# Block attention over pixels: each unit of x but the first loaded by one DMA of 2 MB with 16 KB packets

**Trace summary.** How to read it: one execution, slowest core, us unless ns; L and a number is a source line. 1 busy time by engine, 2 the same in 40 slices (tenths; PEclk the granted TensorE clock), 3 DMA queues, 4 the chain that set the end, 5 groups by cost and what they waited for, 6 DMA issues and landing times.

```text
span 202.6 us, 5342 instructions; the slowest of 8 cores (200.6 to 202.6 us)
## 1 busy us (share of the span) xinstructions
PE 174.9 (86%) x2085; PEld 57.2 (28%) x2087; DVE 137.7 (68%) x240; ACT 77.5 (38%) x158; POOL 4.0 (2%) x19
## 2 busy tenths in 40 slices
PE   6397979999999999999999999999998898968400
PEld 2033232424232332324242324232322324242100
DVE  0004238879697978888887878887869477975940
ACT  2075635354544444434343443535342343500000
POOL 4000000000000000000000000000000300000000
PEclk9879999999999999999999999999999999999955
DMA  4999999999999999999999999999999999999893
GB/s 141 238 320 332 347 331 349 333 379 356 325 320 316 328 330 321 326 338 322 325 334 320 324 332 322 340 317 321 330 340 332 335 387 363 344 346 342 345 361 137
DMA packets 9527, 65.59 MB, mean 324 GB/s; under 512 B 1184, under 2 KB 1312, under 8 KB 5408
## 3 DMA queue, kind: packets, MB, share of 16 engines
q1 hardware_dynamic: 4896, 32.69, 54.9%
q10 hardware_dynamic: 4608, 32.57, 41.2%
HBM read 32.69 MB, written 32.57 MB: 322 GB/s over the span
## 4 chain that ended last, share of the span: by engine, by line
PE 48%; DMA 31%; DVE 9%; issue 4%; ACT 2%; DVEq 0%; ACTq 0%; SPq 0%
PE PS L377 28%; DMA out<-X 14%; DMA X<-x 14%; PE PS L431 8%; DVE X L333 7%; PE PS L391 5%; PE PS L410 5%; DMA par<-params 3%; DVE OF L321 2%; ACT QKG L237 2%; PE PS L397 1%; DVE GT L316 1%; DVEq L48 0%; ACT QKG L239 0%; ACT QKG L242 0%
## 5 line engine op out<-in xcount | busy, mean ns | idle before, releaser
L377 PE MATMUL PS<-X,par 128*32 128x512 f32 (+2 forms) x768 | 94.8, 597 | 5.5 <-DMA par<-params 3.4
L333 DVE SCALAR_TENSOR_TENSOR X<-PS,par,X 128x512 f32<-128x512 f32 (+2 forms) x128 | 84.3, 722 | 0.4 <-PE PS L431 0.4
L242 ACT ACTIVATE QKG<-PS,par 128x496 f32<-128x496 f32 (+1 forms) x84 | 57.1, 680 | 67.4 <-PE PS L377 67.4
L431 PE MATMUL PS<-OF,par 32*128 32x512 f32 (+2 forms) x256 | 36.9, 625 | 4.4 <-DVE X L333 3.5
L316 DVE STREAM_TRANSPOSE GT<-QKG 128x1024 f32<-128x1024 f32 x16 | 19.9, 1245 | 30.2 <-ACT QKG L239 16.1
L377 PEld LDWEIGHTS PS<-X,par 128*32 128x32 f32 x768 | 19.4, 110 | 57.8 <-issue 56.0
L391 PE MATMUL PS<-QKG 128*64 128x64 f32 x512 | 19.6, 226 | 4.6 <-issue 2.9
L321 DVE STREAM_TRANSPOSE OF<-PS 128x1024 f32<-128x1024 f32 x16 | 20.0, 1248 | 4.8 <-PE PS L410 4.8
L391 PEld LDWEIGHTS PS<-QKG 128*64 128x64 f32 x512 | 16.9, 138 | 18.2 <-issue 18.2
L410 PE MATMUL PS<-GT,PT 32*32 32x256 f32 x512 | 21.4, 386 | 0.1
L431 PEld LDWEIGHTS PS<-OF,par 32*128 32x128 f32 x256 | 10.6, 183 | 14.0 <-issue 13.6
(11 more groups left out here) (19 smaller groups left out, 16.9 us busy)
## 6 DMA issues: line engine op xcount, KB each, us to landing
X<-x SPq DMA_DIRECT2D x16, 1024.0 KB, 26.9
out<-X ACTq DMA_DIRECT2D x16, 1024.0 KB, 22.2
X<-x SPq DMA_DIRECT2D x14, 992.0 KB, 27.1
out<-X ACTq DMA_DIRECT2D x14, 992.0 KB, 24.0
X<-x SPq DMA_DIRECT2D x2, 768.0 KB, 24.0
out<-X ACTq DMA_DIRECT2D x2, 768.0 KB, 7.6
par<-params SPq DMA_DIRECT2D x1, 64.0 KB, 9.7
par<-params SPq DMA_DIRECT2D x1, 51.5 KB, 6.9
```

The costliest lines, as they stand in the source:

```text
L242: nc.scalar.activation(kept, made, ACT.Identity, bias=bias[:, kind:kind + 1]).then_inc(qkg_kept, 1)
L333: nc.vector.scalar_tensor_tensor(out=place, in0=made, scalar=bias[:, OUT_BIAS:OUT_BIAS + 1], in1=place, op0=ALU.add, op1=ALU.add).then_inc ...
L377: mm = nc.tensor.matmul(PS[quarter(r), proj_bank(u, j), 0:row_size(u)], W[:, kind, :], slot_rows(u, h, r, 1), start=True, stop=True)
L431: mm = nc.tensor.matmul(PS[:, out_bank(u, h) + q, 0:ROWS * PARTCOLS * size], WO[quarter(q), :], mixes, start=True, stop=True)
```

**Timings so far.**

| | before |
|---|---|
| median time | 205.81 us |
| profiled execution, its time | 204.17 us |
| its span, slowest core (all cores) | 202.6 us (200.6 to 202.6) |
| PE busy | 174.9 us (86%) |
| DVE busy | 137.7 us (68%) |
| ACT busy | 77.5 us (38%) |
| HBM read, written | 32.69 MB, 32.57 MB |
| mean rate over the span | 322 GB/s |
| SyncE's queue waiting for stores, L183 | 113.7 us, 16 times |
| load of a full half (1024 KB), issue to landing | 26.9 us, median |
| store of a full half (1024 KB), issue to landing | 22.2 us, median |

**Reference program.**

```python
y = jnp.einsum('oc,bchw->bohw', w_ptg, x) + b_ptg[None, :, None, None]     # 64 -> 3*16 channels
# pad to 512 x 512; unshuffle 8 x 8 pixels into a token; group 4 x 4 tokens into a block
yb = yb.transpose(0, 2, 3, 1).reshape(Nb, BS * BS, C3)
qn, qt, g = yb[:, :, :OUT_CH], yb[:, :, OUT_CH:2 * OUT_CH], yb[:, :, 2 * OUT_CH:]
sa = jax.nn.softmax(jnp.einsum('bik,bjk->bij', qn, qt), axis=2)             # 16 x 16 in a block
o = jnp.einsum('bij,bjc->bic', sa, g)
# shuffle back to pixels, cut to 504 x 504
out = jnp.einsum('oc,bchw->bohw', w_out, o) + b_out[None, :, None, None]    # 16 -> 64 channels
return out + x
```

**Change tried.** In DRAM, x now lies by partition within a unit, the two halves of a partition side by side, so that 16 KB are contiguous. The host lays the input out so. Each unit but the first is loaded by one DMA; unit 0 keeps two, each of one half. The load from unit 8 on is issued after both stores of the unit that had the slot. From unit 1 on TensorE waits once for x, ahead of the first half. The output and the stores keep their form.

```diff
+        def dram_unit(t, u):
+            first = 128 * HALVES * sum(part_size(v) for v in range(u))
+            return t[first:first + 128 * HALVES * part_size(u)].rearrange("(p f) -> p f", p=128)
+
+        def slot_unit(u):
+            return X[:, u % SLOTS, 0:HALVES * part_size(u)]
...
-            def load(u, h):
-                sp.dma_start(slot_part(u, h), dram_part(x, u, h)).then_inc(x_loaded[u % SLOTS][h], 16)
+            def load_half(u, h):
+                half = dram_unit(x, u)[:, h * part_size(u):(h + 1) * part_size(u)]
+                sp.dma_start(slot_part(u, h), half).then_inc(x_loaded[u % SLOTS][h], 16)
+
+            def load(u):
+                sp.dma_start(slot_unit(u), dram_unit(x, u)).then_inc(x_loaded[u % SLOTS][0], 16)
...
-            load(0, 0)
+            load_half(0, 0)
             sp.dma_start(par[:, first], params[:, first]).then_inc(w_loaded, 16)
-            load(0, 1)
+            load_half(0, 1)
             sp.dma_start(par[:, rest], params[:, rest]).then_inc(rest_loaded, 16)
             for u in range(1, SLOTS):
-                for h in range(HALVES):
-                    load(u, h)
+                load(u)
             for u in range(SLOTS, UNITS):
                 for h in range(HALVES):
 
                     sp.wait_ge(out_stored[u % SLOTS][h], times(u - SLOTS))
-                    load(u, h)
+                load(u)
...
-                    if kind == Q:
+                    if kind == Q and (u == 0 or h == 0):
                         pe.wait_ge(x_loaded[u % SLOTS][h], times(u))
...
-        pixels = [pixels_of(padded[image], unit).reshape(-1) for unit in units[part]]
+        pixels = [pixels_of(padded[image], unit).reshape(HALVES, 128, -1).swapaxes(0, 1).reshape(-1)
+                  for unit in units[part]]
```

**Forecast.** It took full DMA engines and TensorE together as the bound. Earlier loads return 2.6 us and perhaps 1 us later, reordering at most about 3 us: 205.8 - 3 = 202.8 us, 8 in 10 between 199 and 208.

**Effect.** Run time went up by 2.0%.

The changed kernel takes 209.27 us (median of 11 runs, 207.77 to 210.6), the kernel before 205.04 us in the same session (10 runs). The ratio is 1.0202, with a 95% interval of 1.0157 to 1.0246: 2% slower. The profiled execution took 210.2 us, with a span of 208.7 us. Some executions of any kernel run slower than the rest, some of them at a lower granted clock; they stay out of the ratios and the spreads.

What follows compares the result with a forecast made beforehand.

Steps and rivals of the forecast that it cites:

- DMA and TensorE bound the kernel together: Whole kernel: DMA share 1.00 or 1.01 from 20 to 180 us, TensorE busy 39.31 of 40 us between 60 and 100 us.
- the queues take turns by packet: Load and store queues: load packets twice as long give loads up to two thirds of the bandwidth while both are full.
- loads would land sooner, stores later and the sum stay: Transfers after issue: loads land earlier, stores later, their sum unchanged; before, a 28.64 us store released a 27.64 us load.
- 45 MB, moved by about 140 us, suffice for unit 14: Load of unit 14: 31 MB of loads and 14 MB of stores, some 140 us against 154.89 us for its first half before.
- TensorE gets back 2.6 us and later 1 us: TensorE at the late projection: regains the 2.6 us by which it is behind its 10.5 us beat, perhaps 1 us later.
- The 2.6 us: Projection at 154.89 us: its lag behind TensorE's 10.5 us beat, claimed as time regained.
- The coarser wait: Unit start needs both halves; its load is issued only when both stores have landed, about 5 us later than the first.
- The start: Start of the kernel: unit 1 needs 3.7 MB by 17.96 us, which the rates were said to allow.
- The way to the other side: Queues take turns by bytes, each load lands a half unit later, 5 us at units 14 and 15: 210 us; slower by over 2%: 0.13.

**Why the prediction was wrong.**

The prediction was 202.8 us, a gain of 3 us, and the kernel lost 4 us. The measured 2% has two parts. The first is that x is waited for and slots are freed by whole units: with whole-unit loads in 8 KB packets the kernel took 1.0078 of before, and the kernel before with nothing changed but that TensorE waits for both halves 1.0108. The second, and the larger, is the 16 KB load packets: with them the kernel took 1.0202 of before, and 1.0254 when timed again, so they are worth 1.2 to 1.8%. Whole-unit loads in long packets leave the load queue empty at times; the next load then starts mostly 4 to 6 us after its issue, and the slow core moves fewer bytes with full DMA engines (326 GB/s from 20 to 180 us, against 337 GB/s before on the same core). That core has the late load of unit 14 in its chain of waits and sets the time. The two sizes are shown by runs; that the empty stretches are how the long packets cost their part is argued from the traces, in which they go together.

- That DMA and TensorE bound the kernel together held. The DMA share stayed at 0.99 to 1.02 until 170 us, and the chain of waits went through a late load.
- That the queues take turns by packet, so that loads get two thirds while both are full, held: 2.12 MB of loads to 1.14 MB of stores in 10 us on core 4, with 148 to 154 packets, against 1.66 to 1.69 MB before. That loads would land sooner, stores later and the sum stay held as well: loads landed after 19.7 us for 2 MB, where 1 MB had taken 26.9 us, stores after 27.4 us instead of 22.2 us. But of the 7.2 us by which the loads land sooner, 5.9 came with whole-unit loads in 8 KB packets already (21.0 us), and of the stores' 5.2 us 2.7 (24.9 us); only the rest can be the turns' work.
- The step that failed is the next one: that 45 MB, moved by about 140 us, suffice for unit 14, so that TensorE gets back 2.6 us and later 1 us. In core 4 of the changed kernel 45.0 MB had moved by 144 us, nearly as forecast, but they were 29.0 MB of loads and 16.0 MB of stores and not 31 and 14: nothing of unit 14 was among them, since only then had the store landed that lets its load be issued. The load took 19.7 us more. In its first 5.4 us it moved no packet, and 3.0 MB of later stores moved beside it. A sum of bytes is a bound on the landing, and no estimate of it, when the load may not be issued before a store has landed. The store and the load that it releases took 56.2 us together, against 57.3 us before, so 1.1 us was won there; but the store was issued 4.8 us later, at 107.46 instead of 102.71 us. Unit 14 was complete at 163.68 us instead of 160.08 us, and before, its first projection had needed only the half that landed at 152.89 us.
- The 2.6 us were too many from the start. The load that the forecast looked at landed at 154.89 us in the kernel before, and its projection began at 155.13 us, after TensorE had stood for 0.9 us. That is all that TensorE waited for x on that core (us in total, times, longest us):

```profile
PE PS L377 <- DMA X<-x: 0.9, 1, 0.9
```

- The coarser wait was named and then left out of the sum. It was worth 2.2 us: with nothing changed but that TensorE waits for both halves the kernel took 1.0108 of before's 206.68 us. In the changed kernel the first projection of unit 14 ran at 163.92 us, 6.7 us after TensorE was ready, and its 16 matmuls took 3.64 us instead of 1.85 us, 1.8 us more, while the granted clock was 0.66 from 160 to 170 us, part of it at 1.2 GHz after the idle time.
- The start, where unit 1 was to be there by 17.96 us, was judged free from a sum of 3.7 MB. Units 0 and 1 of core 4 are 4.1 MB, loads of later units moved beside them, and unit 1 came at 19.4 us. So the start was not free, but with unit 1 loaded by halves the kernel took 1.0258 of before, so it did not set the end.
- What the prediction did not see at all is that the time is that of the slowest of eight cores. It argued from one core. The spread of the cores grew from about 3.4 us to 9 us with the change. When the changed kernel was timed again, the mean of the cores' spans rose from 201.4 to 204.5 us, 3.1 us, and the longest from 203.0 to 208.2 us, 5.2 us (means over the runs compared), so 2.1 us of the loss are spread alone.
- The way to the other side that it named, turns by bytes and each load a half unit later, gave 210 us, near the time measured. That is luck: the packet counts refute turns by bytes.

What stays open: why a load that is issued to an empty load queue starts only some us later, and why core 4 moves only 226 GB/s meanwhile with its engines full (62 to 67 us). Storing alone is not slow as such: core 5 of the same run moved 409 GB/s from 85 to 90 us with next to no loads. That a neighbour core with loads and stores at once takes the difference is argued from the rates of neighbouring cores and not shown; the traces of two cores have no common clock. Nor is it shown that 16 KB packets would cost the same if each half could be waited for by itself: the run with 16 KB stores brought a new cost at the end, and the run with 4 KB stores was held up by ScalarE's issues.

**What to carry to other kernels.**

- When two queues are full, longer packets on one move bandwidth from the other queue to it (two thirds of the bytes here). In a ring of buffers, where a load waits for the store of its slot, ask which transfer the ring is waiting for, and add both: a shorter load and a longer store gave 56.2 us against 57.3 us here. And the shorter load came mostly of issuing fewer, larger loads (21.0 us with 8 KB packets, 19.7 us with 16 KB), which one run with the old packet length tells apart.
- Before adding up bytes to say when a load lands, find when it may be issued. A queue that serves its loads faster also runs empty sooner.
- A merged DMA is also a merged wait. Price it alone, by making the consumer wait for both parts in the kernel as it is: that takes three changed lines, and cost 1.1% here.
- With all cores at the limit of their DMA engines, look at every core's span and rate ahead of and after a change of the transfers. From 60 to 140 us eight smooth streams had 326 to 328 GB/s each; bursty ones had 308 to 335 GB/s, and of those the two highest, 333 and 335, ended first, 8.2 to 9.4 us ahead of the slowest core.

**What the runs showed of the hardware.**

- Two neighbouring cores can end 9 us apart with the same work and full DMA engines (209.2 and 200.1 us) in a kernel whose load queues run empty at times; in the kernel before, where both queues stayed filled, all eight lay within 2.0 us in the profiled execution, and the mean spread over its runs was 3.3 to 3.5 us.
- A load issued while the load queue was empty and stores were queued moved its first packet 5.4 us later (core 4, unit 14), and 1.7 to 6.5 us later in the 24 such cases of that execution.
- A DMA share of 1.00 or more went with 226 to 402 GB/s. The share counts the time of packets under way, and that time varies: a store packet took 0.53 us on core 4 from 62 to 67 us and 0.29 us on core 5 from 85 to 90 us (share times 16 engines times 5 us, by 159 and 284 packets). The rate has to be read beside the share.
- A DMA issue on ScalarE's queue, 338 ns at its shortest, took up to 5.7 us when the stores were cut into 64 DMAs with 4 KB packets, and such issues made up 11.3% of the chain that ended last.
